# Eight-stage transformer kernel: stages without barriers, each layer norm in two halves, fp8 scaling one sequence earlier

**Trace summary.** One profiled execution on the slowest core, in us unless ns is written; L12 is line 12 of the kernel. 1 busy time (PEld: TensorE's weight loads), 2 busy tenths in 40 slices (PEclk: granted clock), 3 DMA queues, 4 the chain that ended last, 5 costly groups with the idle time before them and its releaser, 6 DMA issues. The chain is left out here.

```text
span 1631.0 us, 29120 instructions
## 1 busy us (share of the span) xinstructions
PE 1495.8 (92%) x11301; PEld 1274.0 (78%) x11306; DVE 1039.8 (64%) x1517; ACT 721.5 (44%) x1275; POOL 206.2 (13%) x210
## 2 busy tenths in 40 slices
PE   6897899999999499887789999999999999888998
PEld 3565677878788389765578999999999899787997
DVE  6684577779898566537665555555555555476665
ACT  2462254545454244332334444454444444454453
POOL 3420030000588400000000000000000000000000
PEclk9998899999999699989989999999999999998999
DMA  5213242121200233100320011011110120024331
GB/s 177 69 47 128 61 140 114 44 115 44 114 2 2 84 100 113 49 1 0 113 88 17 39 71 45 39 38 39 53 62 39 39 64 1 27 61 128 113 117 52
DMA packets 27784, 108.09 MB, mean 66 GB/s; under 512 B 5670, under 2 KB 7846, under 8 KB 23142
## 3 DMA queue, kind: packets, MB, share of 16 engines
q1 hardware_dynamic: 24198, 96.93, 17.6%
q0 software_dynamic: 2624, 7.77, 1.7%
q10 hardware_dynamic: 848, 1.77, 0.3%
HBM read 106.00 MB, written 0.46 MB: 65 GB/s over the span
## 5 line engine op out<-in xcount | busy, mean ns | idle before, releaser
L1995 PE MATMUL psum<-a_r_hi,a_p_store 125*128 125x256 f32 x1344 | 259.4, 279 | 1.5 <-issue 0.8
L2148 ACT CAST a_p_store<-psum 125x512 fp32r<-125x512 f32 x168 | 98.5, 586 | 288.4 <-PE psum L2011 286.3
L1995 PEld LDWEIGHTS psum<-a_r_hi,a_p_store 125*128 125x128 f32 x1344 | 216.0, 188 | 8.0 <-issue 1.0
L2282 DVE TENSOR_TENSOR a_p_store<-psum,a_p_store 125x512 fp32r<-125x512 f32 x168 | 116.2, 691 | 160.4 <-ACT a_p_store L2148 160.4
L1995 PE MATMUL psum<-a_r_lo,a_p_store 125*128 125x256 f32 x672 | 186.5, 278 | 0.0
L1194 ACT ACTIVATE c_feat<-psum 125x512 f32<-125x512 f32 x192 | 99.2, 603 | 96.7 <-PE psum L1093 94.5
L1995 PEld LDWEIGHTS psum<-a_r_lo,a_p_store 125*128 125x128 f32 x672 | 126.8, 189 | 6.3
L1972 PE MATMUL psum<-a_t_hi,a_q_hi 128*128 128x500 f32 x336 | 130.1, 443 | 0.1
L1332 DVE SCALAR_TENSOR_TENSOR c_w_all<-c_feat,c_mask_now,c_w_all 125x1024 f32<-125x1024 f32 x88 | 116.6, 1325 | 20.7 <-ACT c_feat L1194 17.6
L2260 DVE TENSOR_REDUCE a_neg_max<-psum 128x1 f32<-128x1500 f32 x56 | 96.4, 1721 | 26.3 <-DVE a_inv L2274 19.6
L2011 PE MATMUL psum<-ident,a_prob 128*125 128x128 f32 x672 | 101.7, 273 | 3.4 <-DVE a_p_store L2282 3.1
(11 more groups left out here) (351 smaller groups left out, 3621.3 us busy)
## 6 DMA issues: line engine op xcount, KB each, us to landing
m_w<-in_m_pack SPq DMA_DIRECT2D x64, 448.0 KB, 3.3
c_ctx_t<-in_ctx_t SPq DMA_DIRECT2D x8, 1500.0 KB, 7.0
c_ctx_r<-in_ctx_r SPq DMA_DIRECT2D x8, 1500.0 KB
a_raw<-in_ctx_t SPq DMA_DIRECT2D x8, 1500.0 KB
a_raw<-in_ctx_r SPq DMA_DIRECT2D x8, 1500.0 KB
a_w<-in_a_w SPq DMA_DIRECT2D x32, 256.0 KB, 2.7
w_o<-in_w_o SPq DMA_DIRECT2D x1, 2048.0 KB, 11.9
f_w<-in_f_w SPq DMA_DIRECT2D x2, 1024.0 KB, 6.8
```

The lines of the kernel that those rows point to most:

```text
L1995: ins = pe.matmul(ps[:, 7, 0:D], p[:, t, :], v[:, t, :], start=(t == 0 and m == 0), stop=(t == KT - 1 and m == 2))
L2148: act.copy(p_hi[:, 4 * u:4 * u + 4, :].rearrange("p t n -> p (t n)"), ps[0:KP, 6, :]).then_inc(p_hi_ready, 1)
L2282: dve.tensor_tensor(p_lo[:, p4, :].rearrange("p t n -> p (t n)"), ps[0:KP, 6, :], p_hi[:, p4, :].rearrange("p t n -> p (t n)").bitcast(F32 ...
```

**Timings so far.**

| what | before |
|---|---|
| time, median of 3 | 1631.23 us (1630.98 to 1632.68) |
| profiled execution | 1632.84 us, span 1631.0 us |
| busy PE / DVE / ACT / POOL | 1495.8 / 1039.8 / 721.5 / 206.2 us |
| PE busy share | 92% |
| mean granted TensorE clock | 0.967 of full speed |
| DMA | 108.09 MB, mean 66 GB/s |

**Reference program.**

```python
# x: 8 sequences x 56 tokens x 256; ctx_2048: 8 x 1500 x 256
x = x + _L0_xattn_ref(_layernorm(x), ctx_2048, itok, ...)     # windowed latent attention, gathered context rows
x = x + _L0_ffn_ref(_layernorm(x), L0_ffn_W1, L0_ffn_W2)      # rounded lookup gelu
x = x + _L1_xattn_ref(_layernorm(x), ctx_2048, mask)          # softmax attention on the context
x = x + _L1_ffn_ref(_layernorm(x), ...)                       # MoE, 16 experts, top 4, shared expert
x = x + _L2_xattn_ref(_layernorm(x), ctx_2048, ctx_2048, ...) # linear attention, relu features
x = x + _L2_ffn_ref(_layernorm(x), ...)                       # fp8-quantised gated FFN
x = x + _L3_xattn_ref(_layernorm(x), ctx_2048, ...)           # full attention, 16 heads of 128
x = x + _L3_ffn_ref(_layernorm(x), ...)                       # MoE, 8 experts, top 2, shared expert

def _layernorm(x, axis=-1, eps=1e-05):
    m = jnp.mean(x, axis=axis, keepdims=True)
    v = jnp.var(x, axis=axis, keepdims=True)
    return (x - m) / jnp.sqrt(v + eps)
```

**Patch.**

- `Block` becomes `Stage`, which only appends each engine's program to its stream: no barrier between stages. What a barrier protected is now waited for by name: SyncE waits for the last matmuls of the stage before (`core.freed`) ahead of its loads, the stores wait for `dve_step`.
- The semaphores are cleared by GpSimd inside the first MoE, and the engines of the next stage wait for `retired`.
- Statistics, power, normalising, turning and the copy of columns run per half (two pairs of sequences): a half has one PSUM bank that holds both 128-column parts, and one copy. The statistics and the normalising stand at the end of the stage before.
- Some output banks change, so that the next stage's first writes meet free banks.
- In the first stage the six index loads go ahead of the weight loads; the memset of all of `lat` (128x4096) in mid-stage becomes one of its padding columns at the start.
- In the third stage peaks and exponents run beside sequences 3 to 6 instead of 4 to 7.
- In full attention the first load of context rows is issued by ACT behind the first turn, so that SyncE's weight loads don't wait for it.

```diff
+class Stage:
+    def __init__(self, nc):
+        self.nc = nc
+    def sync(self, program):
+        program(self.nc.sync)
...
-    def retire_sems(self):
-        self.nc.clear_and_free_semaphores(self.stage_sems)
-        self.nc.all_engine_barrier()
-        self.stage_sems = []
+    def retire_sems(self, pool, sems):
+        self.nc.clear_and_free_semaphores(sems)
+        pool.sem_inc(self.retired, 1)
...
     def row_stats(self, dve, link, a):
         for i in (2 * a, 2 * a + 1):
             ins = dve.bn_stats(self.bn[:, i, :], self.x_rows[:, i, :])
         link(ins)
-    def ln_vector(self, dve, link, k):
-        if k == 0:
-            for a in range(2):
-                self.row_stats(dve, link, a)
-        for i in range(PAIRS):
+        for i in (2 * a, 2 * a + 1):
             ins = dve.bn_aggr(self.mean_var[:, i, :], self.bn[:, i, :])
         link(ins)
-        dve.tensor_scalar(self.var_eps[:, :], self.mean_var[:, :, 1], EPS, None,
+        dve.tensor_scalar(self.var_eps[:, 2 * a:2 * a + 2], self.mean_var[:, 2 * a:2 * a + 2, 1], EPS, None,
                           ALU.add).then_inc(self.ln_stats, 1)
-        dve.wait_ge(self.ln_rstd, k + 1)
-        for i in range(PAIRS):
+    def norm_rows(self, dve, k, a):
+        dve.wait_ge(self.ln_rstd, 2 * k + a + 1)
+        for i in (2 * a, 2 * a + 1):
             dve.tensor_scalar(self.xn_rows[:, i, :], self.x_rows[:, i, :], self.mean_var[:, i, 0:1],
                               self.rstd[:, i:i + 1], ALU.subtract, ALU.mult).then_inc(self.ln_rows, 1)
     def ln_pool(self, pool, k):
-        pool.wait_ge(self.ln_stats, k + 1)
-        pool.tensor_tensor(self.rstd[:, :], self.var_eps[:, :], self.minus_half[:, :],
-                           ALU.pow).then_inc(self.ln_rstd, 1)
+        for a in range(2):
+            pool.wait_ge(self.ln_stats, 2 * k + a + 1)
+            half = slice(2 * a, 2 * a + 2)
+            pool.tensor_tensor(self.rstd[:, half], self.var_eps[:, half], self.minus_half[:, half],
+                               ALU.pow).then_inc(self.ln_rstd, 1)
...
-                ins = pe.transpose(self.psum[:, c, i * P:(i + 1) * P],
+                ins = pe.transpose(self.psum[:, i // 2, (2 * c + i % 2) * P:(2 * c + i % 2 + 1) * P],
                                    self.xn_rows[:, i, c * P:(c + 1) * P], self.ident[:, :])
-        ins.then_inc(self.ln_turned, 1)
+            if i % 2:
+                ins.then_inc(self.ln_turned, 1)
...
+    def ln_scalar(self, act, k, cols=None):
+        for a in range(2):
+            act.wait_ge(self.ln_turned, 2 * self.turn_of[k] + a + 1)
+            act.copy((self.xn_cols if cols is None else cols)[:, :, 2 * a * P:(2 * a + 2) * P],
+                     self.psum[:, a, :].rearrange("p (c n) -> p c n", c=DC)).then_inc(self.ln_cols, 1)
...
-        block = ctx.enter_context(nc.Block(no_gpsimd_drain=True))
+        block = Stage(nc)
         @block.sync
         def _(sp):
+            sp.wait_ge(*core.freed)
...
# first stage
+            link(dve.memset(lat[:, :, :].rearrange("p j (b s) -> p j b s", b=B)[:, :, :, S:SP], 0.0))
             dve.wait_ge(x_loaded, DMA * B)
...
-            link(dve.memset(lat[:, :, :], 0.0))
...
                 core.row_stats(dve, link, a)
+                core.norm_rows(dve, k_ln + 1, a)
             core.dve_n = link.n
+        core.freed = (out_mm, 2)
...
# memory_attention_and_features
-                sequence(b, each_tile={B - 4: peaks, B - 3: exponents(0), B - 2: exponents(EXPONENTS),
-                                        B - 1: exponents(2 * EXPONENTS)}.get(b))
+                sequence(b, each_tile={B - 5: peaks, B - 4: exponents(0), B - 3: exponents(EXPONENTS),
+                                        B - 2: exponents(2 * EXPONENTS)}.get(b))
...
+            for a in range(2):
+                core.norm_rows(dve, k_ln + 1, a)
             keep_kv(B - 1)
             core.dve_n = link.n
+        core.freed = (sum_turned, Z + B)
...
# moe, where it is the first of the two
             core.ln_pool(pool, k_ln)
+            if shared_gate:
+                pool.wait_ge(w_in[0], DMA)
+                pool.wait_ge(up_mm, 1)
+                pool.wait_ge(silued, 1)
+                pool.wait_ge(product, 1)
+                core.retire_sems(pool, past_sems)
```

More of the change, by code:

```diff
@@ L62, in end, with gpsimd, tensor, scalar @@
         self.base, self.n = 0, first + per_turn * turns
+class Stage:
[3 more added lines that the diff above has]
+        program(self.nc.sync)
+    def gpsimd(self, program):
+        program(self.nc.gpsimd)
+    def tensor(self, program):
+        program(self.nc.tensor)
+    def scalar(self, program):
+        program(self.nc.scalar)
+    def vector(self, program):
+        program(self.nc.vector)
 class Core:
@@ L77, in __init__ @@
         self.ident = sb("ident", [P, P])
+        self.b_o = sb("b_o", [P, D])
         self.idle = sb("idle", [P, 512], BF16)
@@ L100, in __init__ @@
         self.fp8_rounded = self.sem("fp8_rounded")
+        self.retired = self.sem("retired")
         self.keep_sems()
@@ L194, in cols_ready @@
     def cols_ready(self, k):
-        return DC * (self.turn_of[k] + 1)
+        return 2 * (self.turn_of[k] + 1)
     def row_stats(self, dve, link, a):
@@ L266, in store @@
     stored = core.sem("stored")
-    with core.nc.Block(no_gpsimd_drain=True) as block:
+    if True:
+        block = Stage(core.nc)
         def write(eng, k):
+            eng.wait_ge(core.dve_step, core.dve_n)
             for b in range(k, B, 2):
@@ L402, in _ @@
             load_rows(sp, 1)
+            for dst, src in ((seg_k, "seg_k"), (win_k, "c_win_k"), (seq_row, "c_seq_row"),
+                             (seg_r, "seg_r"), (win_r, "c_win_r"), (diag, "c_diag")):
+                sp.dma_start(dst[:, :], dram[src]).then_inc(idx_in, DMA)
             sp.dma_start(w_kvc_t[:, :], dram["w_kvc_t"]).then_inc(fold_in, DMA)
@@ L408, in _ @@
                 sp.dma_start(dst[:, :, :], dram[src]).then_inc(query_in, DMA)
-            for dst, src in ((seg_k, "seg_k"), (win_k, "c_win_k"), (seq_row, "c_seq_row"),
-                             (seg_r, "seg_r"), (win_r, "c_win_r"), (diag, "c_diag")):
-                sp.dma_start(dst[:, :], dram[src]).then_inc(idx_in, DMA)
             for dst, src in ((w_uv_t, "w_uv_t"), (w_o, "w_o")):
@@ L687, in _ @@
             link(dve.memset(core.idle[:, :], 0.0))
+            link(dve.memset(lat[:, :, :].rearrange("p j (b s) -> p j b s", b=B)[:, :, :, S:SP], 0.0))
             dve.wait_ge(x_loaded, DMA * B)
-            core.ln_vector(dve, link, k_ln)
+            for a in range(2):
+                core.row_stats(dve, link, a)
+            for a in range(2):
+                core.norm_rows(dve, k_ln, a)
             dve.wait_ge(idx_in, DMA * 6)
@@ L844, in _ @@
                 for f in range(FT0):
-                    ins = pe.matmul(ps[:, 6 + i // 2, (i % 2) * D:(i % 2 + 1) * D],
+                    ins = pe.matmul(ps[:, (7, 0)[i // 2], (i % 2) * D:(i % 2 + 1) * D],
                                     act_t[:, f, i * P:(i + 1) * P], w2[:, f, :],
@@ L876, in _ @@
                 rows = core.x_rows[:, 2 * a:2 * a + 2, :].rearrange("p i d -> p (i d)")
-                link(dve.tensor_tensor(rows, rows, ps[:, 6 + a, :], ALU.add))
+                link(dve.tensor_tensor(rows, rows, ps[:, (7, 0)[a], :], ALU.add))
                 core.row_stats(dve, link, a)
+                core.norm_rows(dve, k_ln + 1, a)
             core.dve_n = link.n
+        core.freed = (out_mm, 2)
 NH2, HD2, FD2 = 16, 16, 64
@@ L1366, in linear_attention @@
         b_v = sb("b_v", [P, D])
-        b_o = sb("b_o", [P, D])
+        b_o = core.b_o
         q_t = sb("q_t", [P, 2, T])
@@ L1378, in linear_attention @@
         loads = ((w_q[:, :, :], "l_w_q"), (w_o[:, :, :], "l_w_o"), (w_qf[:, :], "l_w_qf"), (b_q[:, :], "l_b_q"))
-        block = ctx.enter_context(nc.Block(no_gpsimd_drain=True))
+        block = Stage(nc)
         @block.sync
         def _(sp):
+            sp.wait_ge(core.retired, 1)
+            sp.wait_ge(*core.freed)
             for dst, src in loads:
@@ L1394, in _ @@
         def _(pe):
+            pe.wait_ge(core.retired, 1)
             core.keep_busy(pe, 11)
@@ L1427, in _ @@
                 for c in range(DC):
-                    ins = pe.matmul(ps[:, 6 + i // 2, (i % 2) * D:(i % 2 + 1) * D],
+                    ins = pe.matmul(ps[:, i // 2, (i % 2) * D:(i % 2 + 1) * D],
                                     vals_t[:, c, i * P:(i + 1) * P], w_o[:, c, :],
@@ L1436, in _ @@
         def _(act):
+            act.wait_ge(core.retired, 1)
             core.ln_scalar(act, k_ln)
@@ L1451, in _ @@
         def _(dve):
+            dve.wait_ge(core.retired, 1)
             link = InOrder(dve, core.dve_step, dve0)
-            core.ln_vector(dve, link, k_ln)
             dve.wait_ge(w_in, n_in)
@@ L1476, in _ @@
                 rows = core.x_rows[:, 2 * a:2 * a + 2, :].rearrange("p i d -> p (i d)")
```

(38 more changed lines are left out.)

**Effect.** Faster: a run takes 3.1% less time than it did.

| | before | after |
|---|---|---|
| median | 1631.95 us (1630.98 to 1633.11, 4 runs) | 1580.1 us (1578.45 to 1587.02, 4 runs) |
| profiled execution, span | 1632.84 us, 1631.0 us | 1587.02 us, 1585.7 us |
| ratio, 95% interval | | 0.969, 0.966 to 0.972 |
| PE busy, mean granted clock | 1495.8 us, 0.967 | 1491.9 us, 0.979 |
| stretches at half clock (1.2 of 2.4 GHz), summed within the span | 107.6 us | 67.0 us |

The change took 52 us off; 33 were summed and 1600 us forecast, with 1590 as the lower bound. TensorE's (PE's) work is nearly the same; its standstills shrank. The profiled execution after was the longest of its four.

What follows compares the result with a forecast made beforehand. TensorE is busy for 92% of the span, so only its standstills can be won: 14 + 9 + 2 + 3.5 + 4 + 0.5 = 33 us, or 1598, taken as 1600 us, between 1590 and 1611; faster 0.96.

Steps and rivals of the forecast that it cites:

- Fp8 rounding ahead of the first MoE: Before the first MoE, TensorE stands 16.33 us for GpSimd's rounding; moved one sequence ahead, rounding ends near 507 us: 14 us off.
- First stage: In the first stage, the smaller memset and earlier indices take most of 3.6 and 3.0 us: 4 us off.
- Lookup stage and memory attention: Into lookup, weights load 2 us earlier: 2 us; into memory attention, first matmuls need only the context: 3.5 us off.
- Store: Around the store, the missing barriers give 0.5 us.
- Ordinary boundaries: Into linear attention, fp8 stage, full attention, last MoE: 6.3 us from statistics to last copy becomes about 4; 2.3 each, 9 together.
- full attention's boundary: Into full attention, one of four ordinary boundaries: no barrier and the first half done beside the second give 2.3 us.
- new waits on weights: No place named: some weight load becomes the new wait, so 1598 us was taken as 1600.
- The way to slower: In memory attention, earlier peaks find gathered fp8 rows not landed; DVE and TensorE stand: 42 us lost, 1640 us; slower 0.02.

**Why the prediction was wrong.**

The change made the kernel faster by 52 us, from 1631.95 to 1580.1 us, where 33 were summed and 1600 us forecast with 1590 as the lower bound. The direction and the places were right; the sum lacked terms.

- **Main cause.** The largest part is the missing barriers, and the forecast priced what they held back too low: barriers and halved layer norms together had 15 of its 33 us (9 at four boundaries, 2 and 3.5 at two more, 0.5 at the store), beside a part of the 14 at the first MoE. With a barrier put back behind each stage of the changed kernel it took 1611.9 us: 32 us more by the medians, 28 by the ratios to the kernel before on each one's own chip. From the other side: early fp8 scaling, an early GpSimd code switch and the moved context load together took only 18.9 of the 52 us off the kernel before with its barriers kept. What those edits, the layer norm in halves (4.6 us by the medians) and the first stage's order (5.5) leave is 52 - 18.9 - 4.6 - 5.5 = 23 us. That is an estimate of what the old barriers cost, and 18 to 29 us are as good: the change itself measured 47 us on a second chip, the halves 1.3 us by the traces, the first stage's order 2.4 us by the ratios. It also holds the 3 us of the context load, which paid only without barriers, and the changed output banks, which no run isolates.
- **Fp8 rounding ahead of the first MoE** was forecast at 14 us, with the boundary. It measured 16.1 in the traces. With the fp8 work alone moved one sequence ahead in the kernel before, the time fell by 11 us and TensorE's standstill from 16.33 to 4.14 us; without barriers nothing was left of it. Right.
- **First stage**, forecast 4 us: 5.4 in the traces; with the old loads and memset put back in the changed kernel it took 5.5 us more by the medians, 2.4 by the ratios, and the wait of 3.6 us for the turned table was back. Right in size. That the memset did it and not the index loads (the last one landed 0.6 and 2.4 us earlier in two traces) is likely, but not shown.
- **Lookup stage and memory attention**, forecast 2 and 3.5 us: 3.2 and 3.9. Right. **Store**, forecast 0.5: 0.9.
- **Ordinary boundaries**, forecast 2.3 us each at four, as 4 us would remain of a chain of 6.3. The chain from the last statistics to the last column copy went from 6.3 to 3.6 us at the last MoE, so the size of 4 us was right, and 2.4 us were won there. Linear attention won 4.0: before, its first matmul waited 2.0 us for its weights, which now leave earlier. The fp8 stage won nothing (-0.4): its all-reduce begins 5.9 us behind GpSimd's last power before and 5.6 us in the changed kernel, and the power of the second half ended 4.3 us behind the last matmul where the whole one ended 3.9 us behind it, as DVE now normalises the first half before it adds the second. With whole layer norms in the changed kernel this boundary was 0.9 us shorter, which fits.
- **The step that failed: full attention's boundary**, forecast 2.3 us, measured 9.0. The sum took the wait ahead of GpSimd's power as the wait for its variance. In the kernel before the power came 7.2 us after the variance, because GpSimd first had to change its code back from the all-reduce, and began on that only behind the barrier. One added power behind the all-reduce, ahead of the barrier, made the kernel before 7.4 us faster (ratio 0.9946, 0.993 to 0.996). The mark in the trace was an idle time of 30.67 us with the releaser "issue", where the other seven powers have the variance as releaser; those 7 us alone would have moved the forecast to 1593 us. This is the largest term that the sum lacked, and it is also a part of what the barriers held back.
- On this the Trainium skill (GPSIMD Engine Reference, Instruction dispatch) says that the first call of freshly loaded GpSimd code pays about 6 us with no visible instruction. The traces agree: 5.6 to 5.9 us passed from a power to the first all-reduce. The way back, from the all-reduce to the next power, took 7.09 us, a little more.
- **A second missing term: context rows in full attention.** The prediction left out the move of the first context load from SyncE to ACT. In the changed kernel it is worth 3.1 us: with the load given back to SyncE alone, the head projections took 48.1 us, not 45.0, TensorE's longest wait there grew from 3.3 to 7.5 us, and the time rose by 4 us (intervals overlapping). In the kernel before the same move brought 1.1 us at that place in one trace and nothing in another.
- **The rest** is 5.4 us inside stages whose work didn't change, and its cause is in part open. Stretches at half clock (1.2 of 2.4 GHz) fell from 107.6 us to 67.0 and 48.7 us in two executions. In the lookup stage, memory attention and linear attention, 3.3 of the 5.4 us, they fell from 7.6, 7.3 and 10.2 us to 4.7, 0 and 6.8. But in full attention behind its first scores, 2.2 us, both traces have 6.8 us of them. The longest stretch, 27.3 us at 533 us, began as TensorE's work ran out ahead of the first MoE and lasted 3 us into its experts; most of it fell on idle time and cost nothing. Whether fewer standstills keep the clock up was not tested alone.
- The forecast also took 2 us off its own sum for new waits on weights. They came (3.1 and 2.3 us for a first-stage weight in two traces, 1.9 and 1.8 in the first MoE), but inside stretches that won more than forecast.
- The way to slower, peaks that find the gathered fp8 rows not landed, didn't occur: memory attention took 341.4 us from first to last matmul in the changed kernel and 341.8 before.

**What to carry to other kernels.**

Price a barrier by what stands behind it (weight loads, matmuls that need no new rows, GpSimd's code changes), not by the time that it takes itself (0.6 us in the kernel before, from the last statistics at 778.72 us to the next stage's first load at 779.27); here an estimated 18 to 29 us came from eight and one more. Look for idle time whose releaser is "issue" on the engine that a short serial chain runs through: here the plain instruction behind GpSimd's all-reduce paid 7 us, and one dummy instruction placed early hid that. A background task that ends after the loop it runs beside should be started one turn earlier before its speed is looked at.

**What the runs showed that was not expected.**

- The change of GpSimd's code took 7.1 us from an all-reduce to a plain operation when it could start at once, and 8.75 us (779.36 to 788.11 us) behind the barrier, where full attention's loads of 2.6 MB started in the same microseconds. Whether they made it longer was not tested.
- Moving one 1.5 MB load from one issuing engine to another gave 3.1 us in one kernel and 0 to 1.1 us in another with the same surrounding code.
- Four executions of the changed kernel spread over 8.6 us (1578.45 to 1587.02), those of the kernel before on the same chip over 2.1 us; on a second chip it was 3.2 us against 6.0. The longest had its first stage end 4 us later than the short one that was profiled: 1.2 us of it in more idle time (its wait for `w_uk_t` was 3.1 us against 2.3), the rest in matmuls that took longer, with 3.4 us at half clock against none. Over the whole span it had 18 us more at half clock.
- Kernels with barriers came out alike: 1611.2 us with the early fp8 scaling, the early code switch and the moved load, 1611.9 us with the halves and the new order in the first stage as well. What the halves and the order bring shows only without barriers, or the put-back barriers cost as much more than the old ones; no run tells these apart.
